# Softmax attention: one exponential over two score banks, and two banks instead of three for the row maxima

## The chip, the cores and the metric

The kernel is one program on one core of one Trainium2 chip. The metric is the device time of one execution in microseconds (us), lower is better. Five engines work at once and wait for each other by semaphores: PE (TensorE, matmuls), ACT (ScalarE), DVE (VectorE), POOL (GpSimd) and SP (SyncE, which here issues the DMAs). PE writes into PSUM, which has eight banks of 128 partitions x 512 fp32 values. In the profile PEld are PE's weight loads and PE its matmuls.

## The reference, cut to what matters

The whole function is a softmax attention, a feed-forward layer, a gated linear attention and the feed-forward layer again, over x of shape (4, 512, 256), each with a layer norm ahead and a residual behind. The change is in the first:

```python
mixed = (x @ Wqkv.T).reshape(sq, b, nh, 3, hn)       # 16 heads of 16 channels, 4 batches, 512 tokens
attn = jnp.einsum('gqd,gkd->gqk', q, k) * norm        # 64 pairs of batch and head, 512 x 512 each
attn = jax.nn.softmax(attn, axis=-1)
ctx  = jnp.einsum('gqk,gkd->gqd', attn, v)
```

## The kernel before

`softmax_attention` (from L152) works in 8 groups (`groups`, one for each batch and half of the heads), each with 8 heads in 2 quads of 4. A group is 8 chunks (`chunks`): chunk c is a quad and one of 4 tiles of 128 tokens. Scores are computed twice. First as 128 queries x 512 keys (`max_scores`, L404, matmul L418), only so that DVE can take each query's negated maximum (`negated_max`, L682, reduce L686): 4 such tiles a chunk, 32 a group. Then, six chunks later (`lag = 6`), transposed, as 128 keys x 512 queries with the maximum already subtracted by extra rows of the operands (`probs_chunk`, L421, matmul L437): ACT takes their exponential (`exponentials`, L599, L605) into `probs`, and PE multiplies them with the values (`context`, L441, L453, which accumulates 4 chunks into `ctx_acc`). The maxima get into the operands through a transpose (`transpose_max`, L393, L395), a copy by ACT (L618) and DMAs of SP (`rows`, L310, L317). The stacked operands of the next group are also laid out by DMAs (`restack`, L296, L306), behind those of `rows` in SP's queue.

The order of PE's work is written out by hand in the loop of L547. Slot s*8+c has two halves. In each half PE issues two probability matmuls (of the chunk six slots back) and two maximum matmuls; after them the first half has `context` of the chunk before and what `after_context(s, c)` lists, the second half what `after_scores(s, c)` lists: the next group's projection in batches of three matmuls (c = 1, 2, 3), its values (c = 5, 6, 7, every second group), transposes of maxima and context (c = 0, 4), layer norm transposes (c = 5, 6 in some groups). Several halves have nothing behind the four matmuls. Below, "half c.0" and "half c.1" are the first and second half of slot c of a group. PE executes in this order, so a matmul that waits holds back all that stand behind it. All of these side jobs share the bank `misc`.

The eight banks are three for the transposed scores (`scores_t`), three for the maximum scores (`scores`), `ctx_acc` and `misc`. With `TURNS = 3` a maximum matmul waits for the reduce of three tiles before (`last_use`, L225), a probability matmul for the exponential of three tiles before (L436). In the first six slots, where there are no exponentials yet, the maxima use six banks. When probabilities start, ten matmuls with no use for their result are issued (L426, L427), in both halves of the first chunk.

Of the kernel before, what the change touches and what calls it, by code (L numbers as in the profile page):

```python
# [22 lines left out]
P = 128  # L23
# [128 lines left out]
def softmax_attention(nc, semaphore, x, w_qkv, w_stack, loads, bias_rows, x_tok, xn_hi, xn_lo, ident, ctx_tok):  # L152
# [18 lines left out]
    TURNS = 3  # L171
    with ExitStack() as ctx:
# [32 lines left out]

        scores_t = [psum(f"a_scores_t{i}", [P, SEQ]) for i in range(TURNS)]
        scores = [psum(f"a_scores{i}", [P, SEQ]) for i in range(TURNS)]
# [4 lines left out]
        stack_banks = scores_t[0], scores[2], scores_t[1], scores_t[2]  # L212

        first_scores = scores + scores_t

        def max_bank(g, j):

            n = g * tiles_per_group + j
            return first_scores[n % len(first_scores)][:] if n < wide_tiles else scores[n % TURNS][:]

        def last_wide(bank):

            return max(i for i in range(wide_tiles) if i % len(first_scores) == bank)

        def last_use(n):  # L225

            if n < wide_tiles:
                return n - len(first_scores)
            return n - TURNS if n >= wide_tiles + TURNS else last_wide(n % TURNS)
# [25 lines left out]
        xt = [[scores_t[1 + k][:] for k in range(KD)]]  # L255
# [29 lines left out]
        def _(sp):  # L285
# [10 lines left out]
            def restack(g, quad):  # L296

                i, hs = g % 2, slice(quad * 2, quad * 2 + 2)
                if g >= 2:

                    sp.wait_ge(scores_t_done, 4 * ((g - 2) * chunks + (quad + 1) * TPB))
# [55 lines left out]
        def _(pe):  # L357
            def project_stack(pair, w):

                bank, n = stack_banks[2 * pair + w][:], 0  # L360
# [43 lines left out]
            def max_scores(g, j):  # L404
# [4 lines left out]
                if n == 4:  # L409
                    pe.wait_ge(stack_done, 4)  # L410
# [10 lines left out]
            def probs_chunk(g, c, half):  # L421
# [3 lines left out]
                if n == 0:  # L425
                    for _ in range(10):  # L426
                        pe.matmul(ctx_acc[:], w_hi[:, 0, 0:P], xn_hi[:, 0, 0:SEQ], start=True, stop=True)  # L427
                if t == 0 and half == 0:
                    pe.wait_ge(max_rows[quad], 64 * (g + 1))
                slot = quad * 2 + half  # L430
                for e in range(2):
                    q = 4 * n + 2 * half + e
                    if q < TURNS:
                        pe.wait_ge(max_done, last_wide(TURNS + q) + 1)
                    else:
                        pe.wait_ge(probs_done, q - TURNS + 1)  # L436
                    pe.matmul(scores_t[q % TURNS][:], half_rows(k_stack[i], e, STACK + 2)[:, slot, t * P:(t + 1) * P],  # L437
                              half_rows(q_stack[i], e, STACK + 2)[:, slot, :], start=True,
                              stop=True).then_inc(scores_t_done, 1)

            def context(n):  # L441
# [3 lines left out]
                pe.wait_ge(probs_done, 4 * n + 4)  # L445
# [11 lines left out]
            def after_context(s, c):  # L457
# [21 lines left out]
                elif c == 0 and s == 0:  # L479
                    for k in range(KD):  # L480
                        project(0, 1, k)
# [87 lines left out]
        def _(act):  # L569
# [10 lines left out]
            def take_part(pair, w):  # L580
# [5 lines left out]
                act.activation(taken[:, w, :], stack_banks[n][:], ACT.Identity, scale=part_of[:, 2 - w:3 - w],  # L586
# [76 lines left out]
        def _(dve):  # L663
# [7 lines left out]
            def stack_part(pair, w):  # L671
# [3 lines left out]
                if w == 0:  # L675
                    dve.tensor_tensor(q_stack[0][:, pair, :], stack_banks[n][:], f32(taken[:, w, :]),
# [1163 lines left out]
```

## Time and profile before

| | us |
|---|---|
| median of 3 runs (1213.21 to 1216.74) | 1213.33 |
| profiled execution, device time | 1213.33 |
| its span in the trace | 1211.3 |
| busy PE, DVE, ACT, POOL | 1130.1, 923.1, 772.9, 635.8 |
| attention loop, first tile to last context | about 19.6 to 272.6 |

The span is the time from the first to the last instruction in the trace; 2.0 us lie around it. Everything behind the attention loop starts after it, so what the loop gains or loses moves the end by as much. A busy share of PE counts modelled ends of pipelined matmuls: two matmuls of one row in the timeline, which run in different rows of the array, overlap almost wholly. In the timeline a row is a run of equal instructions: start, time to the end of the last, how many, and in brackets how long the engine was idle before it and who released it.

### The profile page before, as it was taken

What the parts mean: (1) busy time and instruction counts of PE and PEld (TensorE: products, weight loads), DVE (VectorE), ACT (ScalarE), POOL (GpSimd) and SP (SyncE); (2) the same over time, 40 slices, a digit from 0 to 9 for tenths busy, and PEclk for the clock granted to TensorE, in tenths of its full rate; (3) what the DMA queues carried; (4) which work ended last, traced back from release to release, by engine and by line L of the source; (5) the groups of instructions that cost most, each with busy time, mean ns of one, the idle gap of its engine ahead of it and who ended that gap; (6) DMA issues with size and microseconds to landing.
All of it is one profiled execution on the core that took longest, in us unless ns stands there. A gap on an engine that the chain in (4) does not pass through costs nothing. (4 is left out here: it accounts for less than half of the span.)

```text
span 1211.3 us, 22325 instructions
## 1 busy us (share of the span) xinstructions
PE 1130.1 (93%) x7494; PEld 906.3 (75%) x7494; DVE 923.1 (76%) x2124; ACT 772.9 (64%) x1533; POOL 635.8 (52%) x1078
## 2 busy tenths in 40 slices
PE   6999999886977899999999999999999999999768
PEld 4443434336646799999999999999999999999646
DVE  6788887846446788888888888888888888888452
ACT  3366777772435767676777777676777777676324
POOL 4020400000703686777777686777687687767520
PEclk9899999998889999999999999999999999999889
DMA  5343343402102102110211201110201211010020
GB/s 169 54 54 54 54 54 54 54 2 78 44 8 66 46 32 67 47 46 32 82 35 43 81 32 47 66 47 32 81 32 47 73 40 46 32 47 32 17 70 1
DMA packets 23448, 60.49 MB, mean 50 GB/s; under 512 B 3367, under 2 KB 8359, under 8 KB 22183
## 3 DMA queue, kind: packets, MB, share of 16 engines
q1 hardware_dynamic: 23335, 59.07, 18.6%
q8 instruction: 60, 0.98, 0.4%
q14 instruction: 53, 0.43, 0.1%
HBM read 44.67 MB, written 2.33 MB: 39 GB/s over the span
## 5 line engine op out<-in xcount | busy, mean ns | idle before, releaser
L1661 DVE SCALAR_TENSOR_TENSOR l_conv<-l_proj_q,par,l_conv 128x511 f32<-128x511 f32 (+2 forms) x192 | 142.4, 742 | 114.4 <-ACT l_conv L1577 112.1
L686 DVE TENSOR_REDUCE a_neg_max<-a_scores 128x1 f32<-128x512 f32 x244 | 155.0, 682 | 38.3 <-PE a_scores L418 36.5
L605 ACT ACTIVATE a_probs<-a_scores_t 128x512 f32<-128x512 f32 x256 | 138.3, 599 | 60.6 <-PE a_scores_t L437 59.6
L1583 ACT ACTIVATE l_conv<-l_conv,par 128x512 f32<-128x512 f32 x128 | 92.5, 723 | 89.4 <-DVE l_conv L1661 89.4
L1403 POOL TENSOR_TENSOR l_k_tok<-l_normed,k_norm 128x384 f32<-128x384 f32 x64 | 64.9, 1014 | 158.2 <-ACT l_normed L1594 158.2
L1661 DVE SCALAR_TENSOR_TENSOR l_conv<-l_proj_k,par,l_conv 128x511 f32<-128x511 f32 (+2 forms) x192 | 142.8, 744 | 4.6
L1594 ACT ACTIVATE l_normed<-l_turn_q,l_shift,l_scale 128x128 f32<-128x128 f32 x256 | 96.5, 458 | 26.6 <-POOL l_shift L1395 26.6
L1393 POOL TENSOR_TENSOR l_scale<-l_small,l_minus_half 128x8 f32<-128x8 f32 x64 | 105.2, 1644 | 5.0
L1594 ACT ACTIVATE l_normed<-l_turn_k,l_shift,l_scale 128x128 f32<-128x128 f32 x256 | 97.4, 482 | 0.0
L1537 PE MATMUL l_outp<-l_masked,l_values 128*128 128x128 f32 x512 | 89.4, 277 | 0.9 <-DVE x_tok L1689 0.9
L1636 ACT ACTIVATE l_gate<-l_proj_gv 128x512 f32<-128x512 f32 x64 | 38.2, 597 | 79.7 <-PE l_proj_gv L1459 79.7
L1668 DVE TENSOR_TENSOR_SCAN l_decay<-l_keep,ident 128x128 f32<-128x128 f32 x256 | 87.0, 401 | 0.0
L1433 POOL TENSOR_TENSOR l_gated_lo<-l_gated,l_gated_hi 128x512 fp32r<-128x512 f32 x64 | 82.2, 1285 | 8.5 <-ACT l_gated_hi L1617 8.5
L437 PE MATMUL a_scores_t<-a_stack 50*128 50x512 f32 x256 | 73.4, 489 | 7.7 <-ACT a_probs L605 5.4
L92 POOL MEMSET ln_minus_half_b<- 128x4 f32 x1 | 0.1, 102 | 151.6 <-POOLq L767 151.6
L1472 PE MATMUL l_proj_gv<-head_hi,xn_hi 128*128 128x256 f32 x256 | 77.1, 301 | 2.0 <-ACT l_gate L1636 2.0
L1561 PE MATMUL l_outp<-wo_hi,l_gated_hi 128*128 128x256 f32 x256 | 72.0, 281 | 4.1 <-DVE l_gated L1718 2.4
L1540 PE MATMUL l_outp<-l_q_late,l_state 128*128 128x128 f32 x384 | 74.7, 277 | 0.0
L1537 PEld LDWEIGHTS l_outp<-l_masked,l_values 128*128 128x128 f32 x512 | 73.5, 194 | 1.0 <-issue 1.0
L437 PEld LDWEIGHTS a_scores_t<-a_stack 50*128 50x128 f32 x256 | 28.5, 184 | 59.9 <-ACT a_probs L605 40.0
L1479 PEld LDWEIGHTS l_scores<-l_qk 128*128 128x128 f32 x512 | 67.6, 193 | 7.0 <-issue 1.5
L1472 PE MATMUL l_proj_gv<-head_lo,xn_hi 128*128 128x256 f32 x256 | 71.7, 280 | 0.0
(325 smaller groups left out, 3535.3 us busy)
## 6 DMA issues: line engine op xcount, KB each, us to landing
l_keep<-keep_rows SPq DMA_DIRECT2D x64, 448.0 KB, 3.5
a_stack<-a_dense SPq DMA_DIRECT2D x90, 128.0 KB, 5.1
head_raw<-w_heads SPq DMA_DIRECT2D x8, 1024.0 KB, 6.7
x_tok<-x SPq DMA_DIRECT2D x4, 512.0 KB, 8.3
wo_raw<-w_o SPq DMA_DIRECT2D x1, 2048.0 KB, 10.7
out<-x_tok SPq DMA_DIRECT2D x1, 1920.0 KB
a_stack<-a_max_rows_t SPq DMA_DIRECT2D x64, 4.0 KB
ctx_tok<-w_qkv SPq DMA_DIRECT2D x1, 768.0 KB, 6.7
```

The costliest lines, as they stand in the source:

```text
L437: pe.matmul(scores_t[q % TURNS][:], half_rows(k_stack[i], e, STACK + 2)[:, slot, t * P:(t + 1) * P], half_rows(q_stack[i], e, STACK + 2)[: ...
L605: act.activation(probs[:, n % 2, h, :], scores_t[(4 * n + h) % TURNS][:], ACT.Exp, scale=SOFT_SCALE).then_inc(probs_done, 1)
L686: dve.tensor_reduce(neg_max[:, g % 2, at:at + 1], max_bank(g, j), AX.X, ALU.max, negate=True).then_inc(max_done, 1)
L1393: pool.tensor_tensor(scale[:, i, :], small[:, 7, :], minus_half[:], ALU.pow).then_inc(scales_ready, 1)
L1433: pool.tensor_tensor(gated_lo[:, k % 4, :], gated[:], f32(gated_hi[:, k % 4, :]), ALU.subtract).then_inc(gated_lo_done, 1)
L1472: last = pe.matmul(proj_gv[:, t * PAIR:(t + 1) * PAIR], lhs, rhs, start=(j == 0), stop=(j == 3 * KD - 1))
L1537: last = pe.matmul(outp[:, tok], values[:, c % 2, t, e * DK:(e + 1) * DK], masked[:, m, tok], start=True, stop=(t == 0))
L1540: last = pe.matmul(outp[:, tok], state[:, m, t - 1, :], q_late[:, m, (t - 1) * P:t * P], start=False, stop=True)
L1583: act.activation(conv[:, w, m, :], conv[:, w, m, :], ACT.Silu, bias=par[:, h, 2 * TAPS + w:2 * TAPS + w + 1]).then_inc(act_sem[w], 1)
L1594: last = act.activation(normed[:, w, t, :], turn[w][:, t * P:(t + 1) * P], ACT.Identity, scale=scale[:, m, j:j + 1], bias=shift[:, m, j:j ...
L1661: ins = dve.scalar_tensor_tensor(conv[:, w, m, s:], proj[w][:, 0:SEQ - s], par[:, h, tap:tap + 1], conv[:, w, m, s:], ALU.mult, ALU.add)
L1668: last = dve.tensor_tensor_scan(decay[:, tok], keep[:, r, tok], ident[:], 0.0, ALU.mult, ALU.add)
```

## The change

The transposed scores get two tensors of two banks each (`[P, 2, SEQ]`), one for each half of a chunk, instead of three single banks; a half's two matmuls write the two banks of one tensor, with one semaphore increment behind the second, and ACT takes one exponential over 128 x 1024 instead of two over 128 x 512. Two banks, not three, are left for the maximum scores, so a maximum matmul waits for the reduce of two tiles before. In the first six slots the maxima still have six banks, in another order. At the start the second projection of group 0 goes ahead of the first tiles, the side jobs listed in `after_context` come a half earlier in those six slots, and 14 instead of 10 matmuls without a use stand ahead of each half of the first chunk.

```diff
-        scores_t = [psum(f"a_scores_t{i}", [P, SEQ]) for i in range(TURNS)]
-        scores = [psum(f"a_scores{i}", [P, SEQ]) for i in range(TURNS)]
+        scores_t = [psum(f"a_scores_t{i}", [P, 2, SEQ]) for i in range(2)]
+        scores = [psum(f"a_scores{i}", [P, SEQ]) for i in range(2)]
...
         def last_use(n):
+            turns = len(first_scores)
             if n < wide_tiles:
-                return n - len(first_scores)
-            return n - TURNS if n >= wide_tiles + TURNS else last_wide(n % TURNS)
+                return n - turns
+            return n - 2 if n >= wide_tiles + 2 else max(i for i in range(wide_tiles) if i % turns == n % 2)
...
-                if n == 4:
+                if n == 2:
                     pe.wait_ge(stack_done, 4)
...
-                    for _ in range(10):
+                    for _ in range(14):
                         pe.matmul(ctx_acc[:], w_hi[:, 0, 0:P], xn_hi[:, 0, 0:SEQ], start=True, stop=True)
                 if t == 0 and half == 0:
                     pe.wait_ge(max_rows[quad], 64 * (g + 1))
+                if n == 0:
+                    pe.wait_ge(max_done, max_per_chunk * lag)
+                if n >= 1:
+                    pe.wait_ge(probs_done, 2 * (n - 1) + half + 1)
                 slot = quad * 2 + half
                 for e in range(2):
-                    q = 4 * n + 2 * half + e
-                    if q < TURNS:
-                        pe.wait_ge(max_done, last_wide(TURNS + q) + 1)
-                    else:
-                        pe.wait_ge(probs_done, q - TURNS + 1)
-                    pe.matmul(scores_t[q % TURNS][:], half_rows(k_stack[i], e, STACK + 2)[:, slot, t * P:(t + 1) * P],
-                              half_rows(q_stack[i], e, STACK + 2)[:, slot, :], start=True,
-                              stop=True).then_inc(scores_t_done, 1)
+                    last = pe.matmul(scores_t[half][:, e, :],
+                                     half_rows(k_stack[i], e, STACK + 2)[:, slot, t * P:(t + 1) * P],
+                                     half_rows(q_stack[i], e, STACK + 2)[:, slot, :], start=True, stop=True)
+                last.then_inc(scores_t_done, 1)
...
                 elif c == 0 and s == 0:
-                    for k in range(KD):
-                        project(0, 1, k)
                     for w in range(2):
                         project_stack(1, w)
...
-            for k in range(KD):
-                project(0, 0, k)
+            for w in range(2):
+                for k in range(KD):
+                    project(0, w, k)
...
-                        if n >= 0:
-                            after_context(s, c)
+                        after_context(s, c)
                     else:
-                        if n < 0:
-                            after_context(s, c)
                         after_scores(s, c)
...
             def exponentials(n, half):
-                for e in range(2):
-                    h = 2 * half + e
-                    act.wait_ge(scores_t_done, 4 * n + h + 1)
-                    if n >= 2 and h == 0:
-                        act.wait_ge(pv_done, n - 1)
-                    act.activation(probs[:, n % 2, h, :], scores_t[(4 * n + h) % TURNS][:], ACT.Exp,
-                                   scale=SOFT_SCALE).then_inc(probs_done, 1)
+                act.wait_ge(scores_t_done, 2 * n + half + 1)
+                if n >= 2:
+                    act.wait_ge(pv_done, n - 1)
+                act.activation(probs[:, n % 2, 2 * half:2 * half + 2, :], scores_t[half][:], ACT.Exp,
+                               scale=SOFT_SCALE).then_inc(probs_done, 1)
```

DVE's two splits of group 0's projection both move behind the first two reduces.

## Rows read from the trace of the kernel before

**Rows 1.** Busy time by stretch (us): five engines, granted clock, DMA share, GB/s.
```profile
41.20:45.40 4.20, 4.20 (x12) 3.13 (x11) 2.71 (x5) 0.60 (x1) 0.00 (x0) 0.55 0.31 68
45.40:48.60 3.20, 3.20 (x15) 2.10 (x14) 1.29 (x2) 1.09 (x2) 0.00 (x0) 1.00 1.04 178
...
200.00:250.00 50.00, 45.88 (x276) 18.83 (x275) 42.19 (x78) 35.99 (x71) 0.00 (x0) 1.00 0.33 44
250.00:272.00 22.00, 17.78 (x109) 6.10 (x105) 5.49 (x12) 16.97 (x33) 0.00 (x0) 1.00 0.01 1
```
**Rows 2.** Waits from 48.6 to 252 us: total us, times, longest.
```profile
ACT a_probs L605 <- PE a_scores_t L437: 52.0, 75, 2.1
DVE a_neg_max L686 <- PE a_scores L418: 33.1, 55, 1.9
PEld a_scores_t L437 <- ACT a_probs L605: 32.7, 50, 0.8
```
**Rows 3.** Timeline from 249.6 us, group 7: half 6.1, then half 7.0.
```profile
249.74 0.19 PEld L418 LDWEIGHTS a_scores<-a_stack 48*128 48x128 f32 x2
...
250.41 2.48 DVE L686 TENSOR_REDUCE a_neg_max<-a_scores 128x1 f32<-128x512 f32 x4 [0.45 <-PE a_scores L418]
250.81 0.18 PEld L437 LDWEIGHTS a_scores_t<-a_stack 50*128 50x128 f32 x1 [0.65 <-ACT a_probs L605]
...
251.15 0.18 PEld L418 LDWEIGHTS a_scores<-a_stack 48*128 48x128 f32 x1 [0.15 <-DVE a_neg_max L686]
...
251.84 1.06 PE L453 MATMUL a_ctx_acc<-a_probs,a_v_tok 128*32 128x512 f32 x8 [0.20 <-issue]
252.84 0.50 PE L437 MATMUL a_scores_t<-a_stack 50*128 50x512 f32 x2
```
**Rows 4.** Instructions by shape: count, busy us, mean ns, idle before.
```profile
L686 DVE TENSOR_REDUCE a_neg_max<-a_scores 128x1 f32<-128x512 f32 x227 | 144.1, 682 | 33.2 <-PE a_scores L418 33.1
...
L605 ACT ACTIVATE a_probs<-a_scores_t 128x512 f32<-128x512 f32 x256 | 138.3, 599 | 60.6 <-PE a_scores_t L437 59.6
...
L621 ACT ACTIVATE a_stack_w_hi<-a_probs 128x1024 fp32r<-128x1024 f32 x1 | 1.1, 1056 | 4.4 <-DMA a_probs<-w_stack 4.4
```
**Rows 5.** Timeline from 148.9 us, group 4: half 1.1 with a projection batch, then 2.0.
```profile
148.97 0.19 PEld L418 LDWEIGHTS a_scores<-a_stack 48*128 48x128 f32 x2
...
149.63 1.29 DVE L686 TENSOR_REDUCE a_neg_max<-a_scores 128x1 f32<-128x512 f32 x2 [0.74 <-PE a_scores L418]
...
150.52 0.19 PEld L418 LDWEIGHTS a_scores<-a_stack 48*128 48x128 f32 x2
...
151.18 1.29 DVE L686 TENSOR_REDUCE a_neg_max<-a_scores 128x1 f32<-128x512 f32 x2 [0.26 <-PE a_scores L418]
```
**Rows 6.** Timeline from 97.7 us, group 2: maximum matmuls of half 4.0, then context.
```profile
97.74 0.44 PEld L418 LDWEIGHTS a_scores<-a_stack 48*128 48x128 f32 x2
...
98.42 0.16 PEld L453 LDWEIGHTS a_ctx_acc<-a_probs,a_v_tok 128*32 128x32 f32 x8 [0.24 <-issue]
```
**Rows 7.** Timeline from 109.7 us, the step from group 2 to 3.
```profile
109.73 0.19 PEld L418 LDWEIGHTS a_scores<-a_stack 48*128 48x128 f32 x2
...
112.35 0.19 PEld L418 LDWEIGHTS a_scores<-a_stack 48*128 48x128 f32 x2 [1.36 <-DMA a_stack<-a_dense]
```
**Rows 8.** Timeline from 265 us, exponentials after the last maximum.
```profile
265.05 2.07 ACT L605 ACTIVATE a_probs<-a_scores_t 128x512 f32<-128x512 f32 x4 [0.65 <-PE a_scores_t L437]
...
267.71 2.11 ACT L605 ACTIVATE a_probs<-a_scores_t 128x512 f32<-128x512 f32 x4 [0.60 <-PE a_scores_t L437]
```
**Rows 9.** Timeline from 38.5 us, the first probabilities.
```profile
38.58 0.10 PEld L395 LDWEIGHTS a_misc<-ident,a_max_parts 128*32 128x32 f32 x1 [1.15 <-DVE a_dense L668]
...
41.27 4.26 PE L427 MATMUL a_ctx_acc<-xn_hi,a_w_hi 128*128 128x512 f32 x10
...
45.46 0.19 PEld L437 LDWEIGHTS a_scores_t<-a_stack 50*128 50x128 f32 x2 [0.36 <-issue]
...
46.13 2.60 PE L427 MATMUL a_ctx_acc<-xn_hi,a_w_hi 128*128 128x512 f32 x10
```

More of the change, by code:

```diff
@@ L170, in softmax_attention @@
     wide_tiles = lag * max_per_chunk
-    TURNS = 3
     with ExitStack() as ctx:
@@ L211, in softmax_attention @@
         first_banks = (ctx_acc, misc)
-        stack_banks = scores_t[0], scores[2], scores_t[1], scores_t[2]
-        first_scores = scores + scores_t
+        stack_banks = [scores_t[1][:, w, :] for w in range(2)] + [scores_t[0][:, w, :] for w in range(2)]
+        first_scores = [scores[0][:], scores[1][:]] + [scores_t[i][:, e, :] for i in range(2) for e in range(2)]
         def max_bank(g, j):
             n = g * tiles_per_group + j
-            return first_scores[n % len(first_scores)][:] if n < wide_tiles else scores[n % TURNS][:]
-        def last_wide(bank):
-            return max(i for i in range(wide_tiles) if i % len(first_scores) == bank)
+            return first_scores[n % len(first_scores)] if n < wide_tiles else scores[n % 2][:]
         def last_use(n):
+            turns = len(first_scores)
             if n < wide_tiles:
-                return n - len(first_scores)
-            return n - TURNS if n >= wide_tiles + TURNS else last_wide(n % TURNS)
+                return n - turns
+            return n - 2 if n >= wide_tiles + 2 else max(i for i in range(wide_tiles) if i % turns == n % 2)
         def half_rows(stack, e, count):
@@ L251, in copied @@
             return 2 * (g // KD) + 2
-        xt = [[scores_t[1 + k][:] for k in range(KD)]]
+        xt = [[scores_t[0][:, k, :] for k in range(KD)]]
         ln = layer_norm(nc, ctx, semaphore, "a", x_tok, ident, xn_hi, xn_lo, xt, NT, TPB, 1)
@@ L299, in restack @@
                 if g >= 2:
-                    sp.wait_ge(scores_t_done, 4 * ((g - 2) * chunks + (quad + 1) * TPB))
+                    sp.wait_ge(scores_t_done, 2 * ((g - 2) * chunks + (quad + 1) * TPB))
                 for r, (k_part, q_part) in enumerate(((K_HI, Q_HI), (K_LO, Q_HI), (K_HI, Q_LO))):
@@ L358, in project_stack @@
             def project_stack(pair, w):
-                bank, n = stack_banks[2 * pair + w][:], 0
+                bank, n = stack_banks[2 * pair + w], 0
                 for k in range(KD):
@@ L444, in context @@
                 quad, t = c // TPB, c % TPB
-                pe.wait_ge(probs_done, 4 * n + 4)
+                pe.wait_ge(probs_done, 2 * n + 2)
                 if t == 0:
@@ L585, in take_part @@
                     act.wait_ge(stack_done, w + 1)
-                act.activation(taken[:, w, :], stack_banks[n][:], ACT.Identity, scale=part_of[:, 2 - w:3 - w],
+                act.activation(taken[:, w, :], stack_banks[n], ACT.Identity, scale=part_of[:, 2 - w:3 - w],
                                bias=minus_rows[:] if w == 1 else 0.0).then_inc(part_taken, 1)
@@ L675, in stack_part @@
                 if w == 0:
-                    dve.tensor_tensor(q_stack[0][:, pair, :], stack_banks[n][:], f32(taken[:, w, :]),
+                    dve.tensor_tensor(q_stack[0][:, pair, :], stack_banks[n], f32(taken[:, w, :]),
                                       ALU.subtract).then_inc(stack_done, 1)
                 else:
-                    dve.scalar_tensor_tensor(k_stack[0][:, pair, :], stack_banks[n][:], not_rows[:], f32(taken[:, w, :]),
+                    dve.scalar_tensor_tensor(k_stack[0][:, pair, :], stack_banks[n], not_rows[:], f32(taken[:, w, :]),
                                              ALU.mult, ALU.subtract).then_inc(stack_done, 1)
@@ L729, in _ @@
                 stack_part(0, w)
-            split_projection(0, 0)
             for slot in range(groups * chunks + lag):
@@ L737, in _ @@
                 if slot == 0:
-                    split_projection(0, 1)
+                    for w in range(2):
+                        split_projection(0, w)
                     for w in range(2):
```

## The prediction, made before the changed kernel ran

> **What bounds the kernel now.** I read the code's slot table first, then the busy times by stretch, the waits, the groups by shape, and last the timeline of a few halves. The change touches only the attention loop, a fifth of the span. There the busy times show PE at 45.88 of 50 us and DVE at 42.19 [rows 1]: no engine is clearly the limit, so what counts is the order in which they hand work over. The waits show both hand-overs of the loop: ACT waits 52.0 us for transposed scores, PE's weight loads wait 32.7 us, in 50 places, for exponentials, and DVE waits 33.1 us for maximum scores [rows 2]. The 32.7 us are what the change aims at. Whether they are worth anything is to be seen in one half.
>
> Take a half with nothing behind its four matmuls [rows 3]. The maximum loads of half 6.1 stand at 249.74; DVE starts on them at 250.41, 0.67 later. The next half's second probability load waits for an exponential until 250.81 (0.65 of idle PEld). But the maximum load behind it waits too, for the first reduce of half 6.1 (three tiles before), and goes at 251.15. So from second maximum load to second maximum load the half takes 1.41, and the last release in it is the reduce, not the exponential: 0.67 to the start, 0.68 for the first reduce [rows 4], 0.06 to the release. Call this span the gap. I write it for 16 halves of each of 8 groups, since everything PE does hangs on it in program order.
>
> **The change part by part.**
>
> *Two banks for the maxima.* Tile n now waits for the reduce of n-2: the second load of a half waits for the second reduce of the half before. From idle DVE: 0.67 + 1.29 for two reduces [rows 5] + 0.06 = 2.02. That is a floor under every gap that starts with DVE idle. Where PE was itself held by the last reduce, the matmul's latency is partly covered: 0.06 + 0.67 + 0.61 (pitch of four reduces in 2.48, [rows 3]) + 0.68 - 0.64 = 1.38. PE's own work after such a held half with only `context` is 1.53: 0.42 from the second maximum load (97.74 + 0.44 - 0.18 = 98.00) to the context's [rows 6], 1.00 for it (251.84 to 252.84, [rows 3]), 0.11 to the next maximum load. That is more than 1.38, so DVE runs dry again and the next short half pays 2.02. The covers are gone by halves:
>
> - Short halves, which stand at 1.40 now: half 3.1 in groups 1 to 7, 7.1 in groups 1 to 6 (group 7's is followed by no maxima), 0.1 in groups 2 to 7 (its transposes end before 1.40), 5.1 in groups 2 and 4, 6.1 in groups 0, 6 and 7, and 2.1 and 4.1 in group 7. That is 26 x 0.62 = 16.1. Two more, 7.1 of group 0 and 0.1 of group 1, stand at 1.7 and 1.6: +0.8.
> - Halves with one batch of projection or values: 148.97 to 150.52 is 1.55 [rows 5], by others 1.57. Floor 2.02, less 0.13 because the next context follows a held load after 0.42 rather than 0.55: +0.32. They are 1.1 in groups 1 to 6, 5.1 and 6.1 in groups 1, 3, 5: 12 x 0.32 = 3.8.
> - Halves where DVE has side work in between (4.0 and 4.1 with the maxima's split, the low part of a projection and a normalisation, 0.2 each; 2.1 gains 0.1; 5.0 and 6.0 of some groups; 7.0 of group 6 and 3.0, 7.0 of group 7 win 0.26, as the copy of the context is no longer last there): net +2.3, bounds 0 and 4.
> - Given back: at three group ends the maxima wait for the DMAs of the next operands instead. Without them the load at 112.35 would have come at 109.73 + 1.40 = 111.13 [rows 7], so 1.2 of delay costs nothing; the two others have 0.7 and 0.3. Sum -2.2. The DMAs hang on a transpose of half 4.0, so only delay behind it counts, 1.7 in those groups, which is enough.
>
> Halves with context and a batch take 2.4 to 2.6 of PE and stay. Sum 16.1 + 0.8 + 3.8 + 2.3 - 2.2 = +20.8.
>
> *Two banks a half for the transposed scores.* The waits for exponentials [rows 2] vanish: a half's matmuls wait for the half two before. In the halves above the next release is the reduce at 2.02, so the 32.7 us buy nothing; what is late next is the maximum load.
>
> *One exponential of 1024.* No row has it from PSUM. Two of 512 take 138.3 / 256 x 2 = 1.08 of ACT, the copy of 1024 elements from SBUF takes 1.06 [rows 4]. I take 1.05, bounds 0.95 and 1.20. It starts 0.1 later, as it needs both matmuls, and the context waits for it until 0.64 + 1.05 = 1.7 behind the probability load, while the context's turn comes at 0.11 + 2.02 + 0.42 = 2.55: nothing gained or lost in the loop. Cover gone, it costs 0.1 a chunk. That happens in the six chunks after the last maximum, where ACT pauses about 0.6 a chunk for PE, which is in `context` meanwhile [rows 8]: 2.67 a chunk, PE's turn is unchanged, the start 0.1 later, less 0.03 for the shorter exponential: +0.4, bounds -0.5 and +1.5.
>
> The Trainium skill says the opposite may hold (Perfetto Trace Analysis, Optimizing Scalar/DVE Operations): grouping pays where the engine is saturated, an access on PSUM costing ScalarE about 51 ns; by that 128 instructions fewer would be an estimated 6.5 us. The same section says that where an engine is not saturated but causes bubbles on others, breaking up may finish sooner. ACT is busy 35.99 of 50 us here [rows 1], so the second sentence is the one that the trace supports.
>
> *The start.* The first probabilities go at 45.46, released by nothing but the ten matmuls ahead (4.26 us, 0.427 each, clock 0.55); the ten of the second half take 2.60, or 0.25 each, clock 1.00 [rows 1, 9]. Four more each: +1.7 and +1.0. Ahead of them a transpose at 38.58 waits for DVE's low part of a projection [rows 9]. In the new order group 0's values come behind tiles 2 and 3, which wait for stacked operands until about 25.6, so the chain of values and projections through `misc` runs about 1.5 to 2 late, and I put that transpose at about 40.8 and the useless matmuls 1.2 later than before. If the clock rises inside the longer batch, four of them cost 0.25. I take +3.3 in all, bounds +1.9 (only eight matmuls at 0.23 to 0.25) and +4.6. SP's queue is shifted as a whole, with nothing else behind it that is due earlier.
>
> **Sum.** 20.8 + 3.3 + 0.4 = +24.5. The profiled execution took 1213.33, the median of the runs shown: 1237.8, so 1238.
>
> **Rivals.**
> *Faster: the floor lies no later than now.* If the second maximum load could go by 1.40, because reduces or matmul latency shorten on a freer DVE, exponentials alone would count: 5 us from 128 pairs at 0.04, nothing else, as a short half could not fall under 1.38. That is 1208. It decides at a floor of 1.40, which needs 0.62 less than the rows add to. For it speaks that PE has the 32.7 us of waits; against it that the first reduce's release already is the last one in [rows 3]. 0.06.
> *The floor holds only in the short halves,* and batches hide it, and the start costs 1.9: 16.1 - 2.2 + 1.9 = +16, 1229. 0.08, at the range's low end.
> *PE's clock falls.* More pauses in the loop could lower it; at the lower of its levels (1.2 GHz) a matmul takes 0.43, not 0.23. A quarter of the loop there would add over 15 us to the forecast: 1253. Against it: in the 22 us after 250 PE is busy only 17.78 and the clock is 1.00 [rows 1]. Low stretches do come after real idleness (0.55 at 41 us). 0.05.
> *No difference,* if order and waits cancel: 0.03, 1213.
> The forecast has 0.78.
>
> The Trainium skill's rule for matmuls (same page, Optimizing Tensor Performance, Matmuls) is to rotate independent ones through different PSUM banks, so that evacuation overlaps. Six banks are rotated before and after; the trace says which of the two streams needs the third.
>
> **How the numbers follow.** Low bound of the forecast: 20.8 - 2.3 + 1.9 - 0.5 = +19.9, and less where batches hide more; high: 20.8 + 1.7 + 4.6 + 1.5 = +28.6. With the partial rival the range is 1228 to 1244. A measurement tells 0.3% (3.6 us) from no change; faster 0.06, same 0.03, slower 0.91.
>
> **What would show it.** Right: short halves at 2.02 between second maximum loads; PEld at L437 waiting for exponentials almost nowhere; a wait of the maximum loads for reduces of some 10 us in its place, and DVE's idle time before the reduces up from 33 towards 50; group steps 2 to 3 us longer; first probabilities near 48; exponentials near 1.05; all stages behind the loop unchanged. Wrong: gaps of 1.4 in short halves, PE's clock low in the loop, an exponential over 1.3, or a start that is not late.

## The result and the profile after

The changed kernel takes 1235.64 us (median of 4 runs, 1233.41 to 1236.43) against 1213.27 (median of 4 runs of the kernel before, 1211.93 to 1216.74). The ratio is 1.0175, with a 95% interval from 1.0157 to 1.0192: it is slower, by 1.75%. The forecast was 1238. The profiled execution took 1234.63, with a span of 1232.8, against 1213.33 and 1211.3 before.

First the busy times by stretch, as in [rows 1]. The stretches are the two batches of useless matmuls, a piece of the loop, the chunks after the last maximum, and what comes right behind the loop.

```profile
44.80:50.40 5.60, 5.60 (x16) 4.12 (x14) 2.27 (x4) 0.07 (x1) 0.00 (x0) 0.58 0.75 117
50.40:54.60 4.20, 4.20 (x21) 2.91 (x20) 1.29 (x2) 1.03 (x1) 0.00 (x0) 1.00 1.07 130
222.00:272.00 50.00, 44.96 (x246) 18.09 (x246) 38.45 (x70) 30.58 (x37) 0.00 (x0) 1.00 0.25 34
274.00:296.70 22.70, 16.79 (x109) 5.31 (x107) 5.58 (x12) 16.16 (x18) 0.00 (x0) 1.00 0.01 1
296.70:304.00 7.30, 4.18 (x37) 3.73 (x34) 3.86 (x7) 3.29 (x6) 0.00 (x0) 1.00 0.00 0
```

In 50 us of the loop PE now gets through 246 matmuls instead of 276 and DVE through 70 instructions instead of 78 [rows 1]: a tenth less of both in the same time. PE's busy time hardly shows it (44.96 against 45.88). The first row's clock of 0.58 belongs to the start, where it was low until 49.5. The last row covers the first 7.3 us behind the loop, at a clock of 1.00. In the kernel before the clock was low there (second row below), and PE got 23 matmuls done in 7.4 us, not 37 in 7.3. It was also low in a piece of group 3 (first row below), and in the changed kernel it was not:

```profile
113.60:116.80 3.20, 3.20 (x15) 1.37 (x11) 2.07 (x5) 1.35 (x3) 0.00 (x0) 0.52 0.52 69
272.60:280.00 7.40, 5.14 (x23) 4.43 (x24) 3.05 (x6) 3.33 (x6) 0.00 (x0) 0.57 0.00 1
```

The waits of the changed kernel from 54.6 to 276.5 us (total, times, longest), which answer to [rows 2]:

```profile
ACT a_probs L595 <- PE a_scores_t L432: 73.4, 86, 3.1
DVE a_neg_max L676 <- PE a_scores L414: 51.0, 67, 2.8
PEld a_scores L414 <- DVE a_neg_max L676: 27.9, 70, 1.0
PEld a_scores_t L432 <- ACT a_probs L595: 19.1, 31, 0.8
```

The maximum loads wait 27.9 us for reduces, in 70 places. In the kernel before, over the stretch of [rows 2], it was 1.5 us, in 6:

```profile
PEld a_scores L418 <- DVE a_neg_max L686: 1.5, 6, 0.4
```

DVE's idle time went from 33.1 to 51.0. The instructions by shape over the same stretch (count, busy, mean ns, idle before) answer to [rows 4]:

```profile
L676 DVE TENSOR_REDUCE a_neg_max<-a_scores 128x1 f32<-128x512 f32 x228 | 146.4, 684 | 51.0 <-PE a_scores L414 51.0
L595 ACT ACTIVATE a_probs<-a_scores_t 128x1024 f32<-128x1024 f32 x114 | 116.0, 1026 | 73.6 <-PE a_scores_t L432 73.4
...
L432 PE MATMUL a_scores_t<-a_stack 50*128 50x512 f32 x228 | 55.0, 477 | 0.0
```

The exponential of 1024 takes 1026 ns. The matmuls behind the loads that "wait for exponentials" had no idle time at all (0.0 in the last row): PE was still busy with earlier matmuls while its weight loader waited.

Now the half that the forecast rested on, 6.1 of group 7 and then 7.0, in the timeline from 273.8 us, as in [rows 3]:

```profile
273.88 0.19 PEld L414 LDWEIGHTS a_scores<-a_stack 48*128 48x128 f32 x2
...
274.11 0.19 PEld L432 LDWEIGHTS a_scores_t<-a_stack 50*128 50x128 f32 x2
274.31 1.02 ACT L595 ACTIVATE a_probs<-a_scores_t 128x1024 f32<-128x1024 f32 x1 [1.59 <-PE a_scores_t L432]
...
274.55 2.57 DVE L676 TENSOR_REDUCE a_neg_max<-a_scores 128x1 f32<-128x512 f32 x4 [0.96 <-PE a_scores L414]
...
275.29 0.18 PEld L414 LDWEIGHTS a_scores<-a_stack 48*128 48x128 f32 x1 [0.99 <-DVE a_neg_max L676]
...
275.89 0.18 PEld L414 LDWEIGHTS a_scores<-a_stack 48*128 48x128 f32 x1 [0.41 <-DVE a_neg_max L676]
```

The maxima are loaded at 273.88. DVE starts at 274.55, 0.67 later. The first load of the next half goes with the first reduce, at 275.29, and the second with the second, at 275.89. From second load to second load that is 2.00; before it was 1.41. The loads of both probability matmuls of the next half had long gone (274.11). So nothing in this half waits for an exponential any more, and the half is 0.6 longer. A batch half (1.1, group 4) shows the same end, as in [rows 5]:

```profile
163.02 0.19 PEld L414 LDWEIGHTS a_scores<-a_stack 48*128 48x128 f32 x2
...
163.68 1.29 DVE L676 TENSOR_REDUCE a_neg_max<-a_scores 128x1 f32<-128x512 f32 x2 [1.34 <-PE a_scores L414]
...
164.58 0.19 PEld L414 LDWEIGHTS a_scores<-a_stack 48*128 48x128 f32 x1
...
165.02 0.18 PEld L414 LDWEIGHTS a_scores<-a_stack 48*128 48x128 f32 x1 [0.26 <-DVE a_neg_max L676]
```

The batch lets the first load go at its old distance (164.58, 1.56 later), and the second is then held for the second reduce (0.26) and goes at 165.02, 2.00 after the second load of the half before. The start, as in [rows 9]:

```profile
41.64 0.10 PEld L391 LDWEIGHTS a_misc<-ident,a_max_parts 128*32 128x32 f32 x1 [2.69 <-DVE a_dense L658]
...
44.89 5.60 PE L423 MATMUL a_ctx_acc<-xn_hi,a_w_hi 128*128 128x512 f32 x14
...
50.42 0.19 PEld L432 LDWEIGHTS a_scores_t<-a_stack 50*128 50x128 f32 x2 [0.36 <-issue]
...
51.08 3.54 PE L423 MATMUL a_ctx_acc<-xn_hi,a_w_hi 128*128 128x512 f32 x14
```

The delay of second maximum loads against the kernel before, followed through the trace, is 5.9 us at half 6.1 of group 0, 9.2 at the end of group 1, 10.9 early in group 3, 12.8 at its end, 15.9 and 18.3 at the ends of groups 4 and 5, 21.4 at the end of group 6 and 24.5 at the last maximum. At the last `context` it is 24.2, and at the end of the span 21.5. So of 21.5 us the start cost 5.9 and the loop 18.6, and 3.0 came back behind them.

### The profile page after: what moved, and what is told of

Read it like the earlier page. It is cut to its first block and busy times, and to the rows that moved or that the text cites. A ratio compares the mean times of both kernels' runs of the same rounds, so it can differ in the third digit from the quotient of the medians.

```text
span 1232.8 us, 22275 instructions
## 1 busy us (share of the span) xinstructions
PE 1142.6 (93%) x7502; PEld 909.3 (74%) x7502; DVE 925.4 (75%) x2124; ACT 764.5 (62%) x1405; POOL 635.7 (52%) x1078
## 3 DMA queue, kind: packets, MB, share of 16 engines
q1 hardware_dynamic: 23335, 59.07, 18.4%
## 5 line engine op out<-in xcount | busy, mean ns | idle before, releaser
L595 ACT ACTIVATE a_probs<-a_scores_t 128x1024 f32<-128x1024 f32 x128 | 130.1, 1025 | 84.4 <-PE a_scores_t L432 84.2
L414 PE MATMUL a_scores<-a_stack 48*128 48x512 f32 x240 | 76.8, 441 | 15.7 <-DVE a_neg_max L676 12.6
L449 PE MATMUL a_ctx_acc<-a_probs,a_v_tok 128*32 128x512 f32 x512 | 68.2, 604 | 4.3 <-ACT a_probs L595 4.1
```

What stands on the lines that cost most here:

```text
L414: pe.matmul(max_bank(g, j), half_rows(q_stack[i], e, STACK)[:, slot, t * P:(t + 1) * P], half_rows(k_stack[i], e, STACK)[:, slot, :], star ...
L595: act.activation(probs[:, n % 2, 2 * half:2 * half + 2, :], scores_t[half][:], ACT.Exp, scale=SOFT_SCALE).then_inc(probs_done, 1)
```

## The experiments

The theory: two banks for the maxima alone make the loop longer, by a gap of 2.0; the start adds what it delays the first probabilities; the wider exponential is worth nothing. The rivals: the pair of exponentials and its later start cost the time, or start and banks only cost together. Each kernel was compared with the kernel before on the same chip; this one's medians there were 1210.05, 1212.7, 1211.86 and 1210.38 in the four groups of runs. Delays at a point are those of the one profiled execution.

### Two banks for the maxima, alone

```diff
-            return first_scores[n % len(first_scores)][:] if n < wide_tiles else scores[n % TURNS][:]
+            return first_scores[n % len(first_scores)][:] if n < wide_tiles else scores[n % 2][:]
...
-            return n - TURNS if n >= wide_tiles + TURNS else last_wide(n % TURNS)
+            return n - 2 if n >= wide_tiles + 2 else last_wide(n % 2)
```

> The kernel before, with one thing of the change: past the first six slots the maximum scores use two of their three banks (the third stands idle), so a maximum matmul waits for the reduce two tiles before. Probabilities, exponentials and start as before. Forecast theory (the floor under the gap from one half's second maximum load to the next's): short halves go from 1.40 to 2.00 us and halves with one batch from 1.56 to 2.00, as in the changed kernel; that kernel lost 18.6 us between half 6.1 of group 0 and the last maximum, so +17 to +19 us here, about 1231. Rival (the double banks, the wider exponential or the start carry the loss): within 3 us of before.

Measured: 1230.5 us, ratio 1.016 (1.0124 to 1.0195). The short halves went from 1.40 to 2.00 and the batch halves from 1.56 to 2.01, as in the changed kernel, and the last maximum is 18.4 us late. The timeline of half 6.1 of group 7:

```profile
267.80 0.19 PEld L418 LDWEIGHTS a_scores<-a_stack 48*128 48x128 f32 x2
...
268.87 0.18 PEld L437 LDWEIGHTS a_scores_t<-a_stack 50*128 50x128 f32 x1 [0.65 <-ACT a_probs L605]
269.21 0.18 PEld L418 LDWEIGHTS a_scores<-a_stack 48*128 48x128 f32 x1 [0.15 <-DVE a_neg_max L686]
...
269.80 0.18 PEld L418 LDWEIGHTS a_scores<-a_stack 48*128 48x128 f32 x1 [0.41 <-DVE a_neg_max L686]
```

Here the probability load still waits 0.65 for an exponential, since its three banks are as before, and yet the second maximum load stands at the same 2.00 as in the changed kernel. The wait for the exponential is neither what makes the half long nor what would shorten it. This one edit holds the whole loss of the loop. The Trainium skill (Perfetto Trace Analysis, Optimization Strategy) says that the same gap repeating on an engine can mean too few buffers for the next tile; the wait ahead of the second load, 0.41 here and 0.35 or 0.41 in every short half, is such a gap, and the bank count makes it.

### The changed kernel with the old start

```diff
-        first_scores = [scores[0][:], scores[1][:]] + [scores_t[i][:, e, :] for i in range(2) for e in range(2)]
+        first_scores = [scores[0][:], scores[1][:]] + [scores_t[1 - i][:, e, :] for i in range(2) for e in range(2)]
...
-                    for _ in range(14):
+                    for _ in range(10):
...
-            for w in range(2):
-                for k in range(KD):
-                    project(0, w, k)
+            for k in range(KD):
+                project(0, 0, k)
...
-                        after_context(s, c)
+                        if n >= 0:
+                            after_context(s, c)
                     else:
+                        if n < 0:
+                            after_context(s, c)
                         after_scores(s, c)
```

(and the wait at tile 4, `project(0, 1, k)` in slot 0 and DVE's first split ahead of the loop, all as before)

> The changed kernel with the start of before: order of the first slots, 10 matmuls without a use, first tiles in the banks that the stacked projections leave free. Banks, waits and the exponential of 1024 as changed. If start and banks add up: half 6.1 of group 0 within 0.5 us of before, the loop then 18.5 us longer as with two maximum banks alone, last context near 290.0, ratio 1.013 to 1.016. Rival (the double banks themselves delay the start, as all 24 wide tiles must be reduced first): half 6.1 2 us or more late.

Measured: 1227.18 us as the median of five executions (1229.06 with a sixth, which took 3332.76 us and is not in the ratio), ratio 1.0137 (1.0115 to 1.016). The delay is -0.1 at half 6.1 of group 0 and 18.6 at the last maximum. Banks without the start cost what they cost with it.

### The new start with the old banks

The kernel before with the new order of the first six slots and fourteen matmuls:

```diff
-                if n == 4:
+                if n == 2:
                     pe.wait_ge(stack_done, 4)
...
-                    for _ in range(10):
+                    for _ in range(14):
...
-            for k in range(KD):
-                project(0, 0, k)
+            for w in range(2):
+                for k in range(KD):
+                    project(0, w, k)
...
-                        if n >= 0:
-                            after_context(s, c)
+                        after_context(s, c)
                     else:
-                        if n < 0:
-                            after_context(s, c)
                         after_scores(s, c)
```

(and DVE's two splits behind the first two reduces)

> The kernel before with the whole new start, the order of the first six slots and fourteen matmuls without a use in each half, but with three banks for the maxima and single exponentials. It is the complement of the changed kernel with the old start, which stood level with before at half 6.1 of group 0 and 18.6 us behind at the last maximum. If start and banks add up, this one is about 5.9 us behind at half 6.1 (the changed kernel's own delay there), and keeps that to the last maximum (between 4.4 and 5.9, as a slow stretch of PE in group 3 may come or stay away, worth 1.5), and takes about 1217. The rival is what the order alone gave with ten matmuls: only 0.9 at half 6.1, because PE's clock stayed at 1.00 until 41.9; if that belongs to the order with three banks, the four more matmuls a half add about 2, so 3 us at half 6.1, and the rest of the 5.9 belongs to the banks. A transpose of maxima near 41.6 and a low clock from about 36 speak for the first, a transpose near 40.4 and a clock of 1.00 until about 42 for the second.

Measured: 1215.52 us, ratio 1.0031 (1.0007 to 1.0055). First probabilities go at 50.32 (50.42 in the changed kernel), the delay at half 6.1 is 5.8, and it stays at 5.8 through groups 1 and 2, half by half. In group 3 it falls to 4.6, where the low clock of before at 113.3 to 116.7 is absent, and is 4.6 at the last maximum. Its timeline:

```profile
41.95 0.10 PEld L395 LDWEIGHTS a_misc<-ident,a_max_parts 128*32 128x32 f32 x1 [2.60 <-DVE a_dense L664]
...
44.99 5.41 PE L427 MATMUL a_ctx_acc<-xn_hi,a_w_hi 128*128 128x512 f32 x14
...
51.00 3.53 PE L427 MATMUL a_ctx_acc<-xn_hi,a_w_hi 128*128 128x512 f32 x14
```

Start and banks add up: 5.8 and 18.6 against 24.5 for both. (The 18.6 already holds what the absent low clock of group 3 gives back, so it may be counted only once.) In total time the ratios say it less sharply (1.0031 and 1.0137 against 1.0175).

### The order of the first slots, alone

The same without the four more matmuls a half (ten, as before).

> The kernel before with the changed order of the first six slots alone: group 0's second projection ahead of the first tiles, the side jobs of after_context a half earlier, DVE's two splits behind the first reduces; still 10 matmuls without a use. In the changed kernel these matmuls begin 3.7 us later. If the order alone does that: +3 to +4 us, about 1217. If it comes from the two-bank split of the wide tiles or from the clock: under 1.5 us.

Measured: 1214.62 us, ratio 1.0027 (1.0 to 1.0053). At half 6.1 it is only 0.9 late, not the 3 to 4 that the order alone was to cost. Two stretches of its execution:

```profile
36.00:41.90 5.90, 3.74 (x22) 1.81 (x20) 5.50 (x11) 0.86 (x2) 0.00 (x0) 1.00 0.01 3
113.60:123.80 10.20, 10.20 (x36) 3.79 (x38) 5.49 (x12) 2.44 (x5) 0.00 (x0) 0.50 0.27 36
```

PE's clock stood at 1.00 until 41.9, where the kernel with the whole new start had 0.75 and the changed kernel 0.50 over the same 5.9 us. PE issued 22 matmuls in them, against 12 and 11. The transpose of maxima went at 40.41 rather than 41.64 or 41.95, and the ten matmuls took 3.81. The code of this kernel and of the one with the whole new start is the same up to the transpose, and their loads stand within 0.05 of each other until 32.9; by 37.5, with the clock low in one from 35.5 to 38.9, they are 1.52 apart. Later 10.2 us at the lower level, behind the wait for DMAs at the end of group 2, cost 3.3 more than the low stretch of before. So the order put the transpose 1.8 us later than before (38.58, [rows 9]) with the clock high, and 3.1 to 3.4 later with it low.

### Fourteen matmuls instead of ten, alone, and the reverse

```diff
-                    for _ in range(10):
+                    for _ in range(14):
```

> The kernel before with 14 instead of 10 matmuls without a use, nothing else. Forecast: +1.7 us for the first batch if the clock stays at the lower level, +1.0 if it rises within the batch, and +0.9 for the second: +1.9 to +2.6, about 1215.5. Rival (the first batch only fills a wait for DMAs or reduces): +1.0 or less.

Measured in the kernel before: 1211.05 us, ratio 1.0009 (0.9993 to 1.0025). The batches take 5.64 and 3.53 (before 4.26 and 2.60), and half 6.1 is 2.1 late. Of this 1.5 came back, as group 3 had no low clock here, and the last maximum is 0.6 late. The difference is not to be told from nothing in the total.

> The changed kernel with 10 instead of 14 matmuls without a use in each half of the first chunk. In the changed kernel the first probabilities go at 50.42 us and half 6.1 of group 0 stands 5.9 us later than before. In the kernel before, 14 for 10 cost +2.1 us there. If the rest is the order and PE's low clock: first probabilities near 49, half 6.1 about 3.5 to 4 us later than before, ratio to before 1.015 to 1.017. Rival (the batches fill a wait that is there anyway): no difference to the changed kernel.

Measured in the changed kernel with ten: 1236.73 us, ratio 1.0172 (1.0125 to 1.0218). Half 6.1 is 4.6 late instead of 5.9, the last maximum 23.2 instead of 24.5. The two batches are 0.97 and 0.94 shorter, but in this execution the first began 0.42 later and the clock stayed low until 50.3. So the four matmuls a half are 1.3 to 2.3 of the start's 5.9 (1.34 and 0.94 more than the batches of before), and the rest is the order and the clock in it.

### No matmuls without a use

```diff
-                if n == 0:
-                    for _ in range(10):
-                        pe.matmul(ctx_acc[:], w_hi[:, 0, 0:P], xn_hi[:, 0, 0:SEQ], start=True, stop=True)
```

> The kernel before without the 20 matmuls of no use. They take 4.26 and 2.60 us ahead of the first probabilities; the four small DMAs of the first quad's maxima have landed by about 43.2 us. If they only cost time: first probabilities near 43, half 6.1 about 4.9 us earlier, about 1208.5. Rival (they bring PE's clock up from the lower level at 45.0): the clock stays low beyond 45 us, matmuls of 0.42 us instead of 0.23 for several us, and the gain falls to 2 us or less, or turns into a loss.

Measured: 1213.71 us, ratio 1.0 (0.9972 to 1.0028). The first probabilities go 2.8 us earlier, at 42.69, and half 6.1 of group 0 stands 4.1 ahead. But PE's clock is then low well into the loop:

```profile
42.60:61.00 18.40, 18.31 (x62) 7.46 (x64) 11.53 (x23) 8.07 (x16) 0.00 (x0) 0.50 0.65 86
```

PE works without pause (18.31 of 18.40) and gets 62 matmuls done at the lower level. By group 2 the lead has turned into 1.8 of delay, and at the last maximum it is 0.4 ahead, as group 3 had no low clock here. The matmuls without a use buy the higher clock earlier and cost as much as that is worth.

### Two exponentials in the changed kernel

```diff
-                act.activation(probs[:, n % 2, 2 * half:2 * half + 2, :], scores_t[half][:], ACT.Exp,
-                               scale=SOFT_SCALE).then_inc(probs_done, 1)
+                for e in range(2):
+                    last = act.activation(probs[:, n % 2, 2 * half + e, :], scores_t[half][:, e, :], ACT.Exp,
+                                          scale=SOFT_SCALE)
+                last.then_inc(probs_done, 1)
```

> The changed kernel, with two exponentials of 512 for each one of 1024; banks, waits and the release of the bank pair as in the changed kernel. Forecast theory (exponentials lie beside the reduces): within 2 us of the changed kernel, that is ratio to before 1.016 to 1.019. Rival (ACT's cost sets the pace, so the merge gives back 5 us or more of what the banks cost): 1240 or more.

Measured: 1234.42 us, ratio 1.0194 (1.0164 to 1.0225). Gaps are 2.00 as in the changed kernel, the delay is 4.8 at half 6.1 of group 0 and 23.6 at the last maximum, so the loop lost 18.8 with two exponentials and 18.6 with one. By busy time a pair of 512 costs 1.08 of ACT [rows 4] and the one of 1024 costs 116.0 / 114 = 1.02. The wide form saves ACT 0.06 a pair and the loop nothing. Only the chunks after the last maximum show it: at a clock of 1.00 their contexts stand 2.67 apart with two exponentials (287.17 and 289.84 here, the same 2.67 in the kernel before) and 2.62 with one (290.46 and 293.08), some 0.3 us over all of them. This execution's last `context` is 26.2 late all the same, as its clock was low from 289.1 to 295.9. The Trainium skill (Perfetto Trace Analysis, Optimizing Scalar/DVE Operations) gives ScalarE about 51 ns for each access on PSUM, and the 0.06 that one access fewer saves here is near it. It adds that grouping pays if the engine is saturated, and ACT here waits 73.4 us.

### Side work between the two maximum matmuls

If the second maximum load of a half is what waits for a reduce, work put ahead of it should fill the wait. `context` and the side jobs go between the two maximum matmuls of each half, once `context` has begun, first in the kernel before, then in the changed one:

```diff
-                    if s < groups:
-                        for e in range(2):
+                    for e in range(2):
+                        if s < groups:
                             max_scores(s, c * max_per_chunk + 2 * half + e)
...
+                        if e != (0 if n >= 1 else 1):
+                            continue
                         if half == 0:
...
```

> The kernel before, with PE's order alone changed: in each half the context or side jobs go between the two maximum matmuls instead of behind both. DVE then gets its tiles spread out. If the gap is set by the reduces and by DVE running dry during context (forecast theory), a chunk with nothing but context goes from 3.1 to 3.2 us to about 2.7, near DVE's 2.57 for four reduces; with some 15 to 18 such chunks 5 to 8 us less, about 1205. Rival (PE's own work is the limit, as its busy share of 92% says): within 2 us of before.

> The changed kernel with the same order: context or side jobs between the two maximum matmuls of a half. With two banks a tile waits for the reduce of two before; a chunk with only context, at 3.55 us, should come to about 3.1, and halves with a batch from 2.00 towards 1.56. If what the two banks cost comes from their waits stacking up at the end of a half, 8 to 14 us of the 22 come back: ratio 1.006 to 1.012. Rival (two banks cost the same wherever the second load stands): 1.017.

Measured: 1224.53 us before, ratio 1.0094 (1.006 to 1.0127), with the last maximum 11.7 late; and 1236.13 us changed, ratio 1.0181 (1.0138 to 1.0223), with the last maximum 28.3 late. Both expectations missed, though the changed kernel's named this as its rival: nothing came back. A part of both delays is a low clock inside the loop (117.6 to 124.4 and 240.5 to 243.9; 79.9 to 86.7). But where the clock was 1.00 the groups were no better: groups 4 and 5 lost 2.7 together against before, and in the changed kernel groups 4 to 6 lost 8.1, where they had lost 8.6 without the new order. From the timeline of the kernel before with this order, at 221.3 us:

```profile
221.33 0.19 PEld L374 LDWEIGHTS a_misc<-xn_hi,a_w_hi 128*128 128x128 f32 x1 [1.58 <-DVE a_dense L670]
...
222.75 1.29 DVE L688 TENSOR_REDUCE a_neg_max<-a_scores 128x1 f32<-128x512 f32 x2 [0.88 <-PE a_scores L418]
```

In groups 4 to 6 the second load of a half now stands up to 2.7 behind the first, where it was at most 0.44, and DVE idles for its tile. DVE's splits stand behind its reduces, so they are late too, and the next side job waits for the bank `misc` (1.58). The wait was not filled but handed on in a circle.

### Context in the half that has nothing

The same thought without delaying any tile: `context` of slot 3 moves from half 3.0, which already holds a batch, to half 3.1, which holds nothing. In the second kernel slot 7 too, in groups 1, 3 and 5. Both start from the kernel before; the diff is the second's, and the first has `c == 3` alone:

```diff
+                    if n >= 1 and half == (1 if s + 1 < groups and (c == 3 or c == 7 and s % KD == 1) else 0):
+                        context(n - 1)
                     if half == 0:
-                        if n >= 1:
-                            context(n - 1)
                         if n >= 0:
                             after_context(s, c)
```

> The kernel before, with the context of slot 3 of groups 0 to 6 in the slot's second half instead of its first. There the first half has context and a projection batch (2.4 to 2.6 us) and the second nothing, so it stands at the 1.40 of the reduces. Moved, the halves should be 1.56 and 1.6: by the gap theory 0.7 to 0.8 less in each of 6 groups, 4 to 5 us in all, about 1209, and PE's wait for exponentials goes there too. Rival (context is needed early, or another wait takes the place of the empty half's): within 1.5 us of before.

Measured: 1203.75 us, ratio 0.9937 (0.9918 to 0.9955). Slot 3 with the halves behind it is 0.8 to 0.9 shorter in groups 1 to 6, 5.3 in all, and group 0 gave nothing. The last maximum comes 6.0 earlier; beside the 5.3 this is mainly group 3, which had no low clock here. Its profiled execution then lost nearly all of that to the clock:

```profile
254.00:281.00 27.00, 22.79 (x85) 9.25 (x86) 4.09 (x9) 12.37 (x23) 0.00 (x0) 0.50 0.00 1
```

It took 1211.43, the longest of this kernel's seven runs; the others took 1201.56 to 1205.38.

> The kernel before with context in the second half of slot 3 in groups 0 to 6 and also of slot 7 in groups 1, 3 and 5, where the first half has context and a batch of values. By the gap theory alone 0.75 less for each of these too, 2.2 us more than slot 3 alone. Rival: between half 4.0 and the next group lie 12.8 us with the DMAs of the next operands beside them (12.6 us where PE waits for them), so in slot 7 the gain turns into a wait for DMAs, no time saved, and the clock may fall in that wait.

Measured: 1199.24 us, ratio 0.991 (0.9885 to 0.9935). This beats both kernels. The last maximum comes 8.2 earlier, again 1.5 of it by the absent low clock of group 3. Slot 7 gave 0.6 in groups 1 and 3, and nothing in group 5, where the next half waits for the operands' DMAs instead. The timeline of slot 3 in group 2 and the waits from 48 to 245 us:

```profile
92.66 0.19 PEld L374 LDWEIGHTS a_misc<-xn_hi,a_w_hi 128*128 128x128 f32 x1 [0.36 <-issue]
...
93.66 0.19 PEld L418 LDWEIGHTS a_scores<-a_stack 48*128 48x128 f32 x2
...
94.22 0.16 PEld L453 LDWEIGHTS a_ctx_acc<-a_probs,a_v_tok 128*32 128x32 f32 x8 [0.37 <-issue]
```

```profile
PEld a_scores_t L437 <- ACT a_probs L605: 37.7, 62, 0.8
DVE a_neg_max L686 <- PE a_scores L418: 24.5, 53, 1.9
```

`context` now stands behind the maxima of half 3.1, where PE used to wait for a reduce. DVE's idle time fell from 33.1 to 24.5 us. The loads' wait for exponentials rose from 32.7 to 37.7 in a faster kernel, and fell to 19.1 in the slower, changed one: it was no measure of what could be gained. Of the 12.6 us between the medians, 8.2 are the loop's. For the rest the trace offers only PE's clock behind it, which stayed at 1.00 to 286 us in this execution and was low from 273.7 to 280.5 before.

## Why the prediction was right, and where it was not

**The floor.** Forecast 2.02 from three rows, measured 2.00, in every short half and in the kernel with two banks alone. The 26 short halves give 26 x 0.60 = 15.6, for 16.1. The batch halves went from 1.56 to between 1.96 and 2.01, and the `context` behind them gave 0.1 back: +3.9 in all, for 3.8. The two halves at 1.7 and 1.6 gave 0.7, for 0.8.

**Given back at group ends.** Forecast 1.2, 0.7 and 0.3. The steps into groups 3, 5 and 7 changed by -0.6 (2.62 to 2.01), +0.3 (1.71 to 2.00) and -0.1 (2.10 to 2.00), where the short halves' term had charged 0.6 each: 1.2, 0.3 and 0.7 came back, the 2.2 of the forecast.

**Side-work halves.** Net 2.1 for 2.3, but not as composed. Half 4.0 stayed (2.21 to 2.22, forecast 0.2 longer), while 4.1 grew by 0.33, and halves 5.1 and 6.1 that stood at 1.20 grew by 0.4 to 0.5 each, which no term named. Wins of 0.05 to 0.15 behind held `context` halves paid for a part of these.

**The loop as a whole** measured 18.6 for 20.8. Beside the floor's 0.5 the missing term is 1.5 from a low clock that the kernel before had in group 3, just behind its wait for DMAs, and the changed one did not. That clock was visible in the trace of before and was not read.

**The start** is the step that missed: 3.3, bounds 1.9 and 4.6, measured 5.9 here and 5.8 alone. First probabilities were forecast near 48 and went at 50.42. The transpose was put at 40.8 and went at 41.64; the first useless batch started 3.6 later, not 1.2, and took 1.34 more. It was 0.9 for the second, as forecast. The error was to let the batch start follow the transpose at less than its own delay, and to take the clock as given: the low stretch moved with the work (34.7 to 45.0 before, 35.9 to 49.5 after), so work in between was slow as well. What the low clock cost ahead of the transpose is 1.5 where two traces of the same code differ in it.

**The drain** gave -0.3 for +0.4: chunks of 2.62 us (exponentials at 289.38 and 292.00) for 2.67, as the shorter exponential counted and the later start of it did not (with two exponentials in the changed kernel the chunk was 2.67 again).

**"All stages behind the loop unchanged"** was wrong by 2.7 us, and so was what stands ahead of the prediction, that the end moves by as much as the loop. The first matmuls behind the loop ran at 0.57 before and at 1.00 after, and the delay was down by 1.3 at the matmul that stood at 279.9 before. The other 1.4 went in small steps over the rest of the kernel, and no run tells why.

**The total** came nearer than its parts, and that is luck. The misses cancel: +2.6 at the start, -2.2 in the loop, -0.7 in the drain and -2.7 behind it leave the 3.0 us between the forecast's +24.5 and the 21.5 of the spans.

**The forecast waits.** Loads waiting for exponentials were to be almost nowhere; 19.1 us stand there, all of it while PE is busy with earlier matmuls, a row that was there before too. Maximum loads wait 27.9 for reduces, not some 10: the forecast counted only the second load's 0.35 or 0.41 in each short half, and not the first load's 0.98 to 1.05 in 18 of the 26. Most of that is no new idleness; before, the probability loads ahead of it had waited there for exponentials (0.65 of 0.80 in [rows 3]). DVE's idle time, towards 50, was right (51.0), and so was the exponential (1.05 for 1.026).

**The rivals.** The faster case needed a floor of 1.40 and died with the 2.00. The clock did not fall in the loop of the changed kernel (1.00 from 50.4 to past 300). The case of short halves only is refuted by the batch halves.

**Open.** What decides in an execution where the low stretches fall. Every profiled execution has one or two between 33.7 and 50.3 us (to 61.2 without the matmuls of no use). Those near 113 us and from 273 to 290 us came and went between kernels that do the same work there. Hence 1.5 to 3 us of each comparison of single executions may belong to no edit, and 5.9 in the one with 27 us at the lower level.

## What to carry to other kernels

When banks are shared out between two streams on one in-order engine, add up for each stream the span from one load to the next that its consumer allows (latency to the consumer's start, as many of its instructions as must end, the release). The stream with the longer span gets the extra bank. The total of a wait is no measure of its worth: ask which release comes last in the half, and whether PE is streaming meanwhile. Where the order of work is by hand, moving the heavy job out of the half that already has one, into the half in which the engine waits, gave 0.9% without any bank. (The third bank of the maxima is worth 1.6%, the fourth of the transposed scores nothing that the runs can tell.)

## What the runs showed of the hardware

The time of one kernel moves with PE's mean granted clock from run to run. In the 18 runs of the kernel before in one group, 1207.42 us stood at a mean clock of 0.977 and 1220.95 at 0.964, and over all its runs the extremes were 1205.15 at 0.982 and 1220.95 at 0.964. That is a spread of 1.3% of unchanged code, and larger than several of the effects here. Therefore the delay at a named instruction, read off two traces, told more than the totals did.

A wait of PE for DMAs at a group's end was followed by 3.4 us at the lower level before, by 10.2 us in the kernel with the new order, and by none in the changed kernel, whose gap there was the 2.01 of the reduces. Yet it was followed by none either with fourteen matmuls alone, with the whole new start or with `context` moved, whose gaps there were 2.54 to 2.98. So the wait alone does not decide it.
